# The first attention's scores: two heads at the end of a turn, two behind the next keys

## What was changed

TensorE's list puts heads 2 and 3 of the present batch behind the key projection of the next, the first pair's values behind the value projection, and both output products ahead of the next batch's scores of heads 0 and 1. The other engines' lists follow; the pieces go to the end of a turn on ScalarE and, ahead of the two output steps, on VectorE. No arithmetic is added or taken out. The code ahead of the first turn loses heads 2 and 3 (TensorE) and the softmax of heads 0 and 1 (the others), which now stand in the turn.

```diff
 # pe_body
                 A(0)
                 A(1)
+                pe_scores(pe, i, 2)
+                pe_scores(pe, i, 3)
                 A(2)
                 A(3)
-                pe_values(pe, i, 0)
                 A(4)
                 A(5)
+                pe_values(pe, i, 0)
                 turn(0)
                 turn(1)
                 pe_values(pe, i, 1)
                 pe_output(pe, i, 0, parB)
+                pe_output(pe, i, 1, parB)
                 score(0)
                 score(1)
-                pe_output(pe, i, 1, parB)
-                score(2)
-                score(3)
 # act_body
-                act_exp(act, i, 2, parB)
+                act_exp(act, i, 0, parB)
+                act_exp(act, i, 1, parB)
                 if A:
                     act_square(act, a, 0)
+                    act_square(act, a, 1)
+                act_exp(act, i, 2, parB)
                 act_exp(act, i, 3, parB)
                 if A:
-                    act_square(act, a, 1)
                     act_square(act, a, 2)
                     act_square(act, a, 3)
+                    act_k(act, a, 0)
+                    act_v(act, a, 0)
+                    act_k(act, a, 1)
+                    act_v(act, a, 1)
                 act_attention(act, i, 0)
                 if A:
-                    act_k(act, a, 0)
-                    act_v(act, a, 0)
-                piece(0)
-                piece(1)
-                if A:
-                    act_k(act, a, 1)
-                    act_v(act, a, 1)
                     act_qk(act, a, 0)
                 act_attention(act, i, 1)
                 if A:
                     act_qk(act, a, 1)
-                piece(2)
-                piece(3)
-                if A:
-                    act_exp(act, a, 0, parA)
-                    act_exp(act, a, 1, parA)
+                for n in range(4):
+                    piece(n)
 # dve_body, the order after (the steps of prepare, in one turn of a group, left out)
+                dve_bias(dve, i, 0)
+                dve_bias(dve, i, 1)
+                dve_recip(dve, i, 0)
+                dve_recip(dve, i, 1)
                 dve_bias(dve, i, 2)
+                dve_low(dve, i, 0)
                 dve_bias(dve, i, 3)
+                if A:
+                    dve_sum(dve, a, 0)
+                    dve_sum(dve, a, 1)
                 dve_low(dve, i, 1)
                 dve_recip(dve, i, 2)
...
                 dve_recip(dve, i, 3)
...
                 dve_low(dve, i, 2)
...
                 if A:
                     dve_sum(dve, a, 2)
...
+                dve_low(dve, i, 3)
...
                 if A:
                     dve_k(dve, a, 0)
+                    dve_sum(dve, a, 3)
...
                     dve_v(dve, a, 0)
                     dve_k(dve, a, 1)
...
                     dve_v(dve, a, 1)
...
+                dve_attention(dve, i, 0)
+                if A:
                     dve_qk(dve, a, 0)
...
                 dve_attention(dve, i, 1)
                 if A:
                     dve_qk(dve, a, 1)
...
+                for n in range(4):
+                    piece(n)
                 dve_output(dve, i, 0, b, parB)
...
                 dve_output(dve, i, 1, b, parB)
 # pool_body
             if rms and new_group is not None:
+                pool.wait_ge(s_gain, i + 1)
+                settle(pool, s_passed_pool)
                 pool_factors(pool, new_group, parA)
...
-            pool_norm(pool, i, 2)
-            pool_norm(pool, i, 3)
+            for h in range(2):
+                pool_norm(pool, i, h)
             if A:
                 pool_root(pool, a, 0)
                 pool_root(pool, a, 1)
+            for h in range(2, HG):
+                pool_norm(pool, i, h)
+            if A:
                 pool_scale_k(pool, a, 0)
                 pool_scale_k(pool, a, 1)
                 pool_root(pool, a, 2)
                 pool_root(pool, a, 3)
                 pool_gain(pool, a)
-                pool_norm(pool, a, 0)
-                pool_norm(pool, a, 1)
```

More of the change, by code:

```diff
@@ L929, in dve_body @@
             if rms:
+                dve_bias(dve, i, 0)
+                dve_bias(dve, i, 1)
+                dve_recip(dve, i, 0)
+                dve_recip(dve, i, 1)
                 dve_bias(dve, i, 2)
+                dve_low(dve, i, 0)
                 dve_bias(dve, i, 3)
+                if A:
+                    dve_sum(dve, a, 0)
+                    dve_sum(dve, a, 1)
                 dve_low(dve, i, 1)
                 dve_recip(dve, i, 2)
-                if A:
-                    dve_sum(dve, a, 0)
@@ L936, in dve_body @@
                 dve_recip(dve, i, 3)
+                prepare(0)
                 dve_low(dve, i, 2)
-                if A:
-                    dve_sum(dve, a, 1)
-                dve_low(dve, i, 3)
+                prepare(1)
                 if A:
                     dve_sum(dve, a, 2)
[L943 to L946, removed]
+                prepare(2)
+                dve_low(dve, i, 3)
+                prepare(3)
@@ L947, in dve_body @@
                 if A:
                     dve_k(dve, a, 0)
-                prepare(2)
+                    dve_sum(dve, a, 3)
+                prepare(4)
                 if A:
                     dve_v(dve, a, 0)
-                prepare(3)
-                piece(0)
-                if A:
                     dve_k(dve, a, 1)
-                prepare(4)
+                prepare(5)
                 if A:
                     dve_v(dve, a, 1)
+                prepare(6)
+                dve_attention(dve, i, 0)
@@ L959, in dve_body @@
+                if A:
                     dve_qk(dve, a, 0)
-                prepare(5)
+                prepare(7)
                 dve_attention(dve, i, 1)
-                prepare(6)
                 if A:
                     dve_qk(dve, a, 1)
-                prepare(7)
-                piece(1)
+                prepare(8)
+                for n in range(4):
+                    piece(n)
                 dve_output(dve, i, 0, b, parB)
-                if A:
-                    dve_bias(dve, a, 0)
-                    dve_bias(dve, a, 1)
@@ L971, in dve_body @@
[L971 to L975, removed]
                 dve_output(dve, i, 1, b, parB)
-                if A:
-                    dve_low(dve, a, 0)
-                    dve_recip(dve, a, 1)
             else:
@@ L1257, in _ @@
                     pe_turn_q(pe, 1, n)
-            for h in range(HG):
+            for h in range(2 if rms else HG):
                 pe_scores(pe, 1, h)
@@ L1286, in _ @@
                 act_v(act, 1, 0)
-            for h in range(2 if rms else HG):
-                act_exp(act, 1, h, 0)
+            if not rms:
+                for h in range(HG):
+                    act_exp(act, 1, h, 0)
             def body(i, b, parB, bA, parA, extra, hg=None, _=None):
@@ L1323, in _ @@
                 dve_v(dve, 1, 0)
[L1324 to L1328, removed]
-            if not rms:
+            if not rms:
+                for h in range(2):
+                    dve_bias(dve, 1, h)
+                for h in range(2):
+                    dve_recip(dve, 1, h)
+                dve_low(dve, 1, 0)
                 dve_bias(dve, 1, 2)
@@ L1363, in _ @@
                 pool_now(pool, 1, 0, 0)
-            for h in range(2 if rms else HG):
-                pool_norm(pool, 1, h)
+            if not rms:
+                for h in range(HG):
+                    pool_norm(pool, 1, h)
             def body(i, b, parB, bA, parA, _, hg=None, __=None):
```

## What the kernel has to compute

```python
x = x + xattn0(layernorm(x), ctx_1024, ...)     # the change acts here
x = x + ffn0(layernorm(x), ...)
x = x + xattn1(layernorm(x), ctx_1024, mask, ...)
x = x + ffn1(layernorm(x), ...)

def xattn0(hidden_states, encoder_hidden_states, Wq, Wk, Wv, Wo, gq, gk):
    q = (hidden_states @ Wq).reshape(B, Sq, H, D)
    k = (encoder_hidden_states @ Wk).reshape(B, Skv, H, D)
    v = (encoder_hidden_states @ Wv).reshape(B, Skv, H, D)
    q = rmsnorm(q, gq)
    k = rmsnorm(k, gk)
    scores = jnp.einsum('bqhd,bkhd->bhqk', q, k) * scale
    attn = jax.nn.softmax(scores, axis=-1)
    out = jnp.einsum('bhqk,bkhd->bqhd', attn, v)
    return out.reshape(B, Sq, H * D) @ Wo
```

## Baseline

| what | value |
|---|---|
| time, median of 3 runs | 2391.76 us (2390.96 to 2397.86) |
| profiled execution: time, span | 2392.32 us, 2390.4 us |
| busy over the span | PE 85%, VectorE 66%, PE weight load 49%, ScalarE 45%, GpSimd 33% |
| first attention, 96.9 to 876 us | PE busy 700.66 of 779.1 us at a granted clock of 0.99 |
| its last group, 680 to 871.2 us | PE busy 177.45, VectorE 130.85, ScalarE 103.73, GpSimd 98.65 of 191.2 us |

### Its profile

The page is one execution under the profiler, slowest core; times in us unless marked ns, Lnnn a source line. Parts: engine busy times, 40 slices in busy tenths (PEclk is TensorE's granted clock), DMA queues, the critical chain, the costliest instruction groups (busy, mean ns, idle before and its releaser), DMA issues. The chain is left out here.

```text
span 2390.4 us, 46826 instructions
## 1 busy us (share of the span) xinstructions
PE 2029.8 (85%) x11842; PEld 1163.9 (49%) x11872; DVE 1576.2 (66%) x3642; ACT 1086.2 (45%) x2304; POOL 785.1 (33%) x1379
## 2 busy tenths in 40 slices
PE   2689889889999970499848999999999797999999
PEld 1345445445555540244436666666766453444444
DVE  7577777777776655799787868778676679312211
ACT  2445545655565543377633534445444475311211
POOL 1344545545454534556413333333333000000000
PEclk9799999999999985799969999999999898999999
DMA  4333433433234342000014332332222442000000
GB/s 158 85 60 68 103 73 75 97 80 74 53 71 115 70 123 88 40 0 0 6 48 101 84 69 62 102 59 62 54 56 60 111 116 64 1 18 12 7 18 18
DMA packets 367974, 152.93 MB, mean 64 GB/s; under 512 B 341824, under 2 KB 343872, under 8 KB 366336
## 3 DMA queue, kind: packets, MB, share of 16 engines
q1 hardware_dynamic: 367728, 151.73, 27.0%
q10 hardware_dynamic: 144, 0.00, 0.0%
HBM read 63.58 MB, written 4.21 MB: 28 GB/s over the span
## 5 line engine op out<-in xcount | busy, mean ns | idle before, releaser
L604 ACT ACTIVATE l0x_probs<-l0x_score,l0x_bias,l0x_gain_q 128x256 f32<-128x256 f32 x256 | 142.2, 565 | 248.7 <-DVE l0x_bias L751 248.1
L75 PE MATMUL l0x_out<-l0x_W,l0x_oT 128*128 (+1 forms) x768 | 190.8, 387 | 26.8 <-ACT l0x_oT L633 13.9
L604 ACT ACTIVATE l1x_probs<-l1x_masked,l1x_bias 128x256 f32<-128x256 f32 x256 | 127.7, 499 | 153.2 <-DVE l1x_halves L786 87.1
L75 PE MATMUL l1x_proj<-l_xT,l1x_W 128*128 (+1 forms) x1536 | 182.4, 276 | 16.1 <-DVE l1x_W L909 15.5
L75 PE MATMUL l0x_proj<-l0x_W,all_cT 128*128 (+1 forms) x768 | 179.6, 384 | 17.4 <-DVE l0x_W L909 17.4
L75 PEld LDWEIGHTS l1x_proj<-l_xT,l1x_W 128*128 (+1 forms) x1536 | 151.6, 99 | 50.5 <-DVE l1x_W L909 15.9
L1042 POOL TENSOR_SCALAR l1x_recip_up<-l1x_recip,l1x_mask_now 128x2 f32<-128x2 f32 x128 | 47.9, 375 | 378.7 <-DVE l1x_recip L767 280.8
L75 PE MATMUL l1x_out<-l1x_W,l1x_oT 128*128 (+1 forms) x768 | 171.1, 379 | 0.0
L75 PE MATMUL l0x_proj<-l0x_W,l_xT 128*128 (+1 forms) x768 | 171.0, 379 | 0.0
L786 DVE SCALAR_TENSOR_TENSOR l0x_halves<-l0x_probs,l0x_recip_up,l0x_halves 128x256 f16<-128x256 f32 x256 | 112.9, 482 | 52.4 <-POOL l0x_halves L1047 50.2
L2014 PE MATMUL f1w_sums<-f1w_hot,f1w_spread 128*128 128x344 f16 (+1 forms) x688 | 125.1, 333 | 22.9 <-DVE f1w_hot L1997 22.6
(11 more groups left out here) (230 smaller groups left out, 4396.9 us busy)
## 6 DMA issues: line engine op xcount, KB each, us to landing
f1w_idx<-in_gu_idxT SPq DMA_DIRECT2D x32, 344.0 KB, 4.7
l_stage<-in_wq SPq DMA_DIRECT2D x8, 1024.0 KB, 5.2
l_stage<-in_wo SPq DMA_DIRECT2D x8, 1024.0 KB, 9.2
f1w_idx<-in_down_idxT SPq DMA_DIRECT2D x42, 128.0 KB, 2.6
all_x<-in_x SPq DMA_DIRECT2D x4, 1024.0 KB, 13.2
f0w_late<-in_out_wT SPq DMA_DIRECT2D x4, 1024.0 KB, 10.9
out_x<-all_x SPq DMA_DIRECT2D x16, 256.0 KB, 2.0
l_stage<-in_gate_wT SPq DMA_DIRECT2D x3, 1024.0 KB, 5.3
```

Source lines behind the costliest of these rows:

```text
L75: mm = pe.matmul(out, lhs(a, k), rhs(b, k), start=first and n == 0, stop=last and n == len(passes) - 1)
L604: ins = nc.scalar.activation(probs[:, h % 2, qt, :], src, ACT.Exp, bias=bias[:, h, qt:qt + 1], scale=gain_q[:, qt, h:h + 1] if rms else -1 ...
```

## Timing with the edit

Run time went up by 6.0%.

The changed kernel takes 2537.21 us (median of 4 runs, 2536.65 to 2539.33) against 2391.96 us in the same comparison: 1.060 times the time before, 95% interval 1.0585 to 1.0622, or 145 us more. The direction is the one forecast; the time lies far above the range of 2385 to 2460 us.

The account below looks back on a forecast made before the run. It took a loop from scores through softmax, transpose, values and outputs to next scores as the bound: 25.1 us a turn against 23.8, times 32, 42 us slower. It predicted 2432 us, range 2385 to 2460.

Parts of the forecast that it names:

- The wait for transposed keys goes: TensorE, first attention: with the second output product ahead of the scores, the key wait vanishes, gaining up to 40 us.
- The loop of scores, softmax, transpose, values and outputs closes later and sets the turn: First attention: this chain through the engines closes later, making a turn 25.1 us against 23.8.
- VectorE ends the low half of the second head's probabilities at 8.7 us after the first scores: VectorE: third and fourth biases and two sums of squares come first, so the second head's transpose lands near 11.9.
- From that norm to the landing of the last transpose 5.4 us: Fourth head: the stretch behind its norm stays 5.4 us, so the last transpose lands at 17.3 after the first scores.
- Values 1.3 us, two outputs 5.2 us: TensorE, behind the last transpose: values 1.3 us and two outputs 5.2 us, then two scores 1.3 us.
- a wait of 3 us: TensorE would reach the last pair's values at 13.9 and wait about 3 us for the last transpose, landing at 17.3.
- The sum: 25.1 us a turn: First attention: landing at 17.3, values 1.3, two outputs 5.2, two scores 1.3 make 25.1 us against 23.8.
- the forecast 42 us: First attention: 1.3 us more a turn, times 32 turns, makes the kernel 42 us slower.
- Looks and splits of weights, gathered at a turn's end: First attention, end of a turn: this gathered work takes some time back or adds some; no size given.

## Afterwards

### Why the prediction was right in direction and wrong in size

The main cause: the change made the loop through all engines longer than TensorE's own work. The loop is one turn, the work on one batch for a group of four heads: its first two scores, the softmax of four heads, the transpose of the last, the last pair's values, the outputs, the next first scores. In the changed kernel TensorE waits 168.6 us for transposed probabilities, nearly all of it for the last pair's, against 19.6 us before; a turn in which the other engines have no work on weights ("pieces"), 23.8 us before, is 28.4 to 29.6 us. The first attention's 146.5 us more are 94 us of idle time on TensorE and 53 us of the same matmuls at a lower clock.

- *The wait for transposed keys goes, a gain of up to 40 us.* Right: 40.4 us became 4.3 us. With the second output product ahead of the scores the keys have time. Another 25.7 us of waits, for the halves ahead of the output products, went with it, which the forecast had not counted. But neither wait bounds the turn afterwards.
- *The loop of scores, softmax, transpose, values and outputs closes later and sets the turn.* Right, and shown from two sides. With the key work put behind the softmax and behind the halves of the outputs on the three other engines, TensorE's order left as changed, the kernel took 2455.1 us instead of 2537.2. With the second output product put back behind the first two heads' scores on TensorE, and the first two biases ahead of that output step on VectorE, it took 2481.2 us. These two gains, 82 and 56 us, were not tried together, and need not add up. Neither brings the time before back, so neither part costs the 145 us by itself.
- *VectorE ends the low half of the second head's probabilities at 8.7 us after the first scores; its transpose lands at 11.9, and GpSimd's norm of the fourth head (reciprocal to high half) follows.* The times were near (8.5 us; the norm at 11.9), but the second one by luck: no transpose held that norm. It came behind the third head's norm, which the two key powers ahead of it had held back. In the whole kernel GpSimd's norms waited once for a transpose, 2.7 us, where they had waited 60 times, 103.2 us, before.
- *From that norm to the landing of the last transpose 5.4 us, as before, so at 17.3.* This is the first step that failed: the values begin 7.4 us after the norm, 19.3 us after the scores. The sum took the fourth head's low half at its old 0.88 us. In the new order it meets GpSimd's scaling of the keys, and took 2.43 us; with that scaling one step later it took 0.91 us again, and the values began 17.7 us after the scores. That is 1.5 of the 2.0 us. The rest is the 5.4 itself: with the scaling one step later the same stretch still took 5.85 us. On the whole kernel the low halves grew from 112.9 to 164.0 us of VectorE time, and with the scaling one step later they were 121.3 us. The Trainium skill has the rule, in "SBUF — State Buffer", section "Who interferes with whom": a VectorE instruction with two SBUF inputs contends with a GpSimd instruction that reads SBUF. The low half reads probabilities and high halves from SBUF, the scaling reads keys from SBUF, and the trace agrees: 2.43 us against 0.88.
- *Values 1.3 us, two outputs 5.2 us.* The second step that failed: these are durations at full clock. After 4.9 us without a matmul the granted clock in the values was 0.50, so they took 2.53 us, and in the same turn the outputs took 6.46 us (0.80); in the turns on either side only the values were slow, and the outputs took 5.3 us. The forecast had put a wait of 3 us there, itself too short, without asking what the clock would do. With 12 useless matmuls a turn filling part of the wait, the clock stayed at 1.00 in most turns, the values took 1.3 us there, and the kernel came down to 2494.5 us. The Trainium skill's "TensorE: Matmul & The Clock Gate", section "What's actually happening", tells of a gate that lets through either all of the 2.4 GHz pulses or only some; the trace agrees, with 1.00 ahead of the wait and 0.50 behind it.
- *The sum: 25.1 us a turn, 1.3 more than before.* It was short by 2.0 us (landing) and 1.2 us (values) in the plain turns read, and by another 0.1 or 1.3 us (outputs): 28.4 or 29.6 us. Taken over 32 turns, the forecast 42 us became 145. In three turns a wait for an exponential came too, about 2 us each.
- *Looks and splits of weights, gathered at a turn's end, take some back or add some.* They are no large part of it: by the starts of the query projections a turn took 24.81 us on average before and 29.55 us after, 4.7 more, and the plain turns alone grew by 4.6 to 5.8 us. No run moved this work by itself.

What stays open: why the clock stayed low through part of the outputs in every other plain turn and not in the one between, and what both reorderings would give together.

### What to carry to other kernels

When engines with in-order lists pass one batch round a loop, find the loop before reordering: add up its latency from one landing to the same landing a turn later, and ask which list puts work of the *next* batch inside it. Moving work on one engine moves the loop only if the other lists follow: TensorE's old order of outputs and scores with VectorE's new one took 2596 us, worse than both (2392 and 2537 us). And price what a forecast wait does to its neighbours: here the matmuls behind it ran at half clock, and two instructions that had not met before held each other up (2.43 us instead of 0.88).

### What the runs showed of the hardware that was not expected

Useless work made the kernel faster: 12 added matmuls a turn, 2.6 us each time, took it from 2537.2 to 2494.5 us, because the granted clock stayed at 1.00 in most turns where a wait of 4.9 us had brought it to 0.50. Waits of 2.5 us were not alike: with the key work put behind the softmax and the outputs' halves, the same 2.55 us was followed by two outputs in 5.6 us at a granted clock of 1.00 in one turn (895.20 to the scores at 900.80, of which 0.26 is a wait) and in 6.7 us at 0.77 in the turn ahead of it (869.00 to 875.69).
